# A two-layer graph kernel: the relation table of the second layer in rows of four relations instead of eight

**Profile.** How to read it: one execution, slowest core, us unless ns; L and a number is a source line. 1 busy time by engine, 2 the same in 40 slices (tenths; PEclk the granted TensorE clock), 3 DMA queues, 4 the chain that set the end, 5 groups by cost and what they waited for, 6 DMA issues and landing times.

```text
span 7914.0 us, 77431 instructions
## 1 busy us (share of the span) xinstructions
PE 5415.2 (68%) x27115; PEld 2803.9 (35%) x27148; DVE 5484.0 (69%) x8259; ACT 2058.4 (26%) x3765; POOL 5700.7 (72%) x6014
## 2 busy tenths in 40 slices
PE   0009999999999999976756555655555555555553
PEld 0005555555555555543322222222222222222223
DVE  8437766776677667765557777777777777777772
ACT  0000100110011001115633344333334333333441
POOL 5777777777777777745357777777777777777776
PEclk9999999999999999988877666666666666666665
DMA  4412222222222222228965555555555555555552
GB/s 106 115 45 52 50 58 48 48 52 56 48 48 56 51 48 48 58 56 338 396 213 165 165 165 169 166 163 165 164 165 165 167 168 164 165 163 164 165 168 61
DMA packets 392057, 995.10 MB, mean 126 GB/s; under 512 B 171574, under 2 KB 220003, under 8 KB 371060
## 3 DMA queue, kind: packets, MB, share of 16 engines
q0 software_dynamic: 244128, 525.43, 28.3%
q1 hardware_dynamic: 147539, 464.72, 15.9%
HBM read 593.27 MB, written 395.35 MB: 125 GB/s over the span
## 4 chain that ended last, share of the span: by engine, by line
PE 30%; DVE 28%; POOL 22%; DMA 10%; issue 9%; ACT 1%; DVEq 0%; POOLq 0%; SPq 0%; ACTq 0%
PE ps L1008 28%; POOL arena L708 20%; DVE arena L1560 9%; DMA arena<-layer_rows,edge_row_index 6%; DMA layer_rows<-arena 3%; DVE arena L1522 2%; DVE aggregate_nodes L1520 2%; DVE arena L1555 2%; DVE arena L1351 2%; DVE h_nodes L1359 2%; DVE arena L1335 2%; DVE ps L1327 1%; DVE h_nodes L1554 1%; POOL dst_score_at_starts L744 1%; DVE arena L1362 1%
## 5 line engine op out<-in xcount | busy, mean ns | idle before, releaser
L708 POOL DMA_INDIRECT arena<-layer_rows,edge_row_index x5508 | 5218.1, 947 | 1768.0 <-issue 1717.4
L1008 PE MATMUL ps<-arena 128*128 128x396 bf16 (+1 forms) x10752 | 2736.6, 336 | 0.0
L1008 PE MATMUL ps<-h_nodes,arena 128*128 128x396 bf16 (+1 forms) x5376 | 1806.4, 336 | 0.0
L1095 PE MATMUL ps<-arena,weights_and_zeros 128*128 128x384 bf16 (+1 forms) x2144 | 818.3, 382 | 1195.5 <-ACT aggregate_nodes L929 1195.5
L1008 PEld LDWEIGHTS ps<-arena 128*128 128x128 bf16 x10752 | 1044.1, 98 | 784.7 <-issue 18.8
L1359 DVE TENSOR_TENSOR h_nodes<-ps,h_nodes 128x429 f32<-128x429 f32 x672 | 604.9, 900 | 808.7 <-PE ps L1008 808.7
L1560 DVE COPY_PREDICATED arena<-ps,arena 128x3072 f32<-128x3072 uint32 (+2 forms) x405 | 904.1, 2232 | 29.3 <-DVE arena L1522 1.8
L1095 PE MATMUL ps<-h_nodes,weights_and_zeros 128*128 128x384 bf16 (+1 forms) x2144 | 815.5, 380 | 0.0
L1095 PE MATMUL ps<-weights_and_zeros 128*128 128x384 bf16 (+1 forms) x2144 | 808.5, 377 | 0.0
L1095 PEld LDWEIGHTS ps<-arena,weights_and_zeros 128*128 128x128 bf16 x2144 | 237.1, 111 | 1429.9 <-ACT aggregate_nodes L929 1230.9
L1008 PEld LDWEIGHTS ps<-h_nodes,arena 128*128 128x128 bf16 x5376 | 523.8, 97 | 405.5 <-issue 9.1
(11 more groups left out here) (283 smaller groups left out, 6621.1 us busy)
## 6 DMA issues: line engine op xcount, KB each, us to landing
layer_rows<-arena SPq DMA_DIRECT2D x98, 1601.5 KB, 8.2
layer_scans<-weights_and_zeros SPq DMA_DIRECT2D x134, 768.0 KB, 4.1
arena<-layer_rows,edge_row_index POOLq DMA_INDIRECT x5508
layer_scans<-arena SPq DMA_DIRECT2D x52, 1054.0 KB, 4.2
y_in_h_at_starts<-weights_and_zeros SPq DMA_DIRECT2D x52, 1023.0 KB
weights_and_zeros<-y_in_h_at_starts SPq DMA_DIRECT2D x134, 396.0 KB, 4.1
layer_rows<-weights_and_zeros SPq DMA_DIRECT2D x49, 64.0 KB
edge_row_index<-row_of_edge SPq DMA_DIRECT2D x134, 12.0 KB
```

The costliest lines, as they stand in the source:

```text
L708: pool.indirect_dma_start(tile, None, table, bass.IndirectOffsetOnAxis(ap=index, axis=0)) \
L1008: ins = nc.tensor.matmul(found[col % 2][:, 0:wide], onehot[n % 2][:, a, c * P:(c + 1) * P], tparts[i][:, a, 0:wide], start=a == 0 and i == ...
L1095: ins = nc.tensor.matmul(found1[e][:, 0:wide * D], onehot1[:, a, e * P:(e + 1) * P], rows, start=a == 0 and i == 0, stop=a == LOWS - 1 and ...
```

**Old kernel.**

| what | value |
|---|---|
| time, median of 3 runs | 7908.54 us (7907.69 to 7913.15) |
| span of the profiled execution | 7914.0 us |
| POOL (GpSimd) busy | 5700.7 us, 72% |
| DVE (VectorE) busy | 5484.0 us, 69% |
| PE (TensorE) busy | 5415.2 us, 68% |
| ACT (ScalarE) busy | 2058.4 us, 26% |
| table building | about 3580 to 4000 us of the span |
| the groups of the second layer | from there to about 7800 us |

**Computes.**

```python
def _L1_gnn_ref(h, weight, w_comp, self_loop_weight, A1_w, A1_b, A2_w, A2_b, rel_emb, src, dst, etype):
    x = h[src]                                   # (E, 32)
    y = h[dst]
    c = w_comp[etype]                            # (E, 16)
    xb = jnp.einsum('ei,bio->ebo', x, weight)
    msg = jnp.einsum('eb,ebo->eo', c, xb)
    x_hat = x @ A1_w.T + A1_b
    y_hat = y @ A2_w.T + A2_b + rel_emb[etype]
    a = jnp.tanh(jax.nn.relu(jnp.sum(x_hat * y_hat, axis=-1) / scale))
    nei = jax.ops.segment_sum(a[:, None] * msg, dst, num_segments=N)
    curr = h[src[last_e]] @ self_loop_weight
    h_new = jnp.where((in_deg > 0)[:, None], nei + curr, jnp.zeros_like(nei))
    return jax.nn.relu(h_new)

h = jnp.maximum(_layernorm(x, axis=-1), 0.0)
x = x + _L0_gnn_ref(h, attn_w, src, dst)
h = jnp.maximum(_layernorm(x, axis=-1), 0.0)
x = x + _L1_gnn_ref(h, ..., src, dst, edge_type_86)
```

**Change tried.** The constant of relations in a row, R8, goes from 8 to 4. A node then has 22 rows of 165 floats (4 + 33 + 128) in place of 11 rows of 297 (8 + 33 + 256). A PSUM bank of 16 relations fills four rows and no longer two. The last bank of 6 relations now needs two copies on VectorE: four relations, and the two left over. Row index and place in the row come from the edge type by a shift of 2 and no longer 3. In the groups, two conditional copies (of 64 and of 32 values an edge) remain of three (128, 64 and 32).

```diff
-R8 = 8
+R8, SHIFT = 4, 2
...
-        bits = [ps[:, 6, K1 * R8 + i * K1:K1 * R8 + (i + 1) * K1].bitcast(u32) for i in range(3)]
+        bits = [ps[:, 6, K1 * R8 + i * K1:K1 * R8 + (i + 1) * K1].bitcast(u32) for i in range(SHIFT)]
...
-                    act.activation(tb[:, b, 2 * q:2 * q + 2, M1:W1], ps[:, q, :].rearrange("p (r c) -> p r c", r=2),
+                    act.activation(tb[:, b, 4 * q:4 * q + 4, M1:W1], ps[:, q, :].rearrange("p (r c) -> p r c", r=4),
                                    ACT.Copy).then_inc(s_ev_act, 1)
...
-            done(v.tensor_scalar(hrow, eti, 3, None, ALU.logical_shift_right))
+            done(v.tensor_scalar(hrow, eti, SHIFT, None, ALU.logical_shift_right))
...
-                    if wide == PB * D:
-                        to, of = tb[:, b, 2 * q:2 * q + 2, M1:W1], ps[:, q, :].rearrange("p (r c) -> p r c", r=2)
-                    else:
-                        to, of = tb[:, b, 2 * q, M1:M1 + wide], ps[:, q, 0:wide]
-                    v.tensor_copy(to, of).then_inc(s_ev_dve, 1)
+                    rows, rest_of = divmod(wide, R8 * D)
+                    to, of = tb[:, b, 4 * q:4 * q + rows, M1:W1], ps[:, q, 0:rows * R8 * D]
+                    if rest_of:
+                        v.tensor_copy(tb[:, b, 4 * q + rows, M1:M1 + rest_of], ps[:, q, rows * R8 * D:wide])
+                    v.tensor_copy(to, of.rearrange("p (r c) -> p r c", r=rows)).then_inc(s_ev_dve, 1)
...
-                for i in range(2):
-                    v.tensor_scalar(bits[i][:, 0:k], rel[:, b, 0:k], R8 >> (i + 1), None, ALU.bitwise_and)
-                done(v.tensor_scalar(bits[2][:, 0:k], rel[:, b, 0:k], 1, None, ALU.bitwise_and))
+                for i in range(SHIFT):
+                    ins = v.tensor_scalar(bits[i][:, 0:k], rel[:, b, 0:k], R8 >> (i + 1), None, ALU.bitwise_and)
+                done(ins)
...
-                for i in range(3):
+                for i in range(SHIFT):
                     half = (R8 >> (i + 1)) * D
                     v.nop(nofuse=True)
                     done(v.copy_predicated(rows[:, :, M1:M1 + half], spread(bits[i][:, 0:k], [P, k, half]),
```

More of the change, by code:

```diff
@@ L74 @@
 EPS = 1e-5
-assert 2 * (GROUPS - NB + 1) == J and PB == 2 * R8 and CN % 2 == 0 and GROUPS1 % 2 == 0 and 0 < KT < K1
+assert 2 * (GROUPS - NB + 1) == J and R8 == 1 << SHIFT and PB == 4 * R8 and CN % 2 == 0 and GROUPS1 % 2 == 0 and 0 < KT < K1
 assert J == LOWS * (HIGHS - 1) + TALL and COLS0 % BATCH == 0 and 2 * BATCH <= PC - AHEAD0 + 1 and HIGHS <= NS
```

**Effect.** Change in run time: +0.23%.

The changed kernel takes 7928.62 us (median of 12 runs, 7924.1 to 7934.37) against 7911.49 us for the kernel before (12 runs, 7907.03 to 7915.39), a ratio of 1.0023 with a 95% interval of 1.0014 to 1.0031. It is slower by 17 us, 0.23%. The forecast was 7947 us with a range of 7930 to 7962: the right side, but 18 us too high, and just outside the range. The kernel before came out 3 us above the 7908.5 us that the forecast started from; as a difference the forecast was +39 us, and +17 us were measured. The profiled executions differ by 14.6 us (7914.0 and 7928.6 us). Where a run's time and its span are both known, the time is 1.8 us longer, so the profiled execution of the kernel before is some 7915.8 us, a little slower than all 12 of its runs.

A forecast was written before the change was run, and what follows sets the result against it. GpSimd's gather issue was taken to bound the group loop and stores the table stage. 7908.5 us plus 46 for the larger table minus 7 for the drain gave 7948; the prediction was 7947 us, range 7930 to 7962.

The forecast's parts named there:

- the drain: After the last gather: one copy saved in the last full group, a third in the tail, less landing; some 7 us saved.
- The main cause of the slowdown: Table stage, bound by its stores: a node stores 3,566 floats in place of 3,203, 11.3% more, costing 46 us.
- ScalarE's feature copy: Table stage: the copy doubles, at most another 0.5 us a column, hidden in ScalarE's buffer wait and the column's growth.
- The term: Table stage: 18.2 MB of added stores at 396 GB/s take 46 us.
- The next gather comes no earlier: Group loop: GpSimd's own issue sets the pace, 1.255 us a gather; without the 3.67 us copy VectorE only waits longer.
- A gather is not issued faster for fewer bytes: Group loop: rows of 660 in place of 1,188 bytes should not be issued faster; 34-float gathers take 969 ns.
- VectorE's saved time: Group loop: without the 3.67 us copy VectorE waits longer for rows to land, already 5.8 us a group.
- The counter-case: Group loop: gather issue falls with row bytes, 2% over some 2,950 gathers, 74 us, giving 7874 us; faster by over 0.2%: 4%.

**Why the prediction was wrong.**

The change makes a table row hold four relations in place of eight. The forecast was +46 us in the stage that builds the table, 0 in the group loop, and -7 us in the drain after the last gather: 7947 us. It measured 7928.62 us against 7911.49.

**The main cause of the slowdown was named rightly.** The kernel is slower because each store of the table that GpSimd later gathers from writes 3,566 floats a node in place of 3,203, in a stage that waits for its stores. The stage ends 40 us later (4046.0 in place of 4006.1 us of the span). With the changed kernel's stores cut back to 3,203 floats and everything else kept, it ends at 4006.3 us, and the kernel takes 7896.94 us where the kernel before takes 7921.34 beside it. ScalarE's feature copy, 809 in place of 507 ns, stayed hidden, as forecast.

**Its size was a little too large: 40 us, not 46.** The term divided the extra 18.2 MB by the mean rate of the stage, 396 GB/s. The stage's rate rose with the larger stores (400 GB/s from 3700 to 3900 us, 396 before). 18.2 MB in 40.2 us is 453 GB/s: the extra bytes cost less than the stage's mean byte. Whether that is a part of each store that does not grow with its bytes, or time before in which the stage did not wait for its stores (ScalarE waited 47.0 us of the stage for TensorE before and 27.0 us after), no run tells apart. The Trainium skill, in "DMA: Bandwidth & Descriptors", section "Anatomy of one DMA — SWDGE (gpsimd) path", gives a DMA a fixed part and a part of bytes / 436e9 seconds, fitted on DMAs that GpSimd issues; by that figure the extra bytes would take an estimated 42 us. The measured 40.2 us lie nearer to that than to 46; but these stores are issued by SyncE, and no run here shows their fixed part.

**"The next gather comes no earlier" failed. This is the step that put the measured time outside the range:** without what the loop gave back the kernel would have taken an estimated 7950 us (7928.6 + 22), inside it. The forecast took the group loop (GpSimd gathers table rows for 24 edges a partition at a time, VectorE works on them) as GpSimd's own pace, 1.255 us a gather, because all its idle time was labelled "issue". The mean hid two things: a gap of 0.30 us, which hardly varies, and a hold: once in 110 gathers the gap could be up to 2.4 us longer. In the kernel before 23 such holds made 20.7 us; in the changed kernel they made 0.2 us, and the stretch from the first to the last table gather shrank from 3738.6 to 3716.6 us. 40.2 - 21.9 - 6.3 us, with 2.6 us more in the rest, is the 14.6 us between the two profiled executions; the medians differ by 17.1. A second profiled execution of the changed kernel took 3720.8 us for the same stretch, with 1.4 us of holds, so the 22 us are good to some 4.

**Two parts of the change can take the holds away, and they overlap.** Without the conditional copy of 3.7 us, and nothing else changed, the kernel before has 2.7 us of holds in place of 20.7 and takes 18.7 us less (7902.62 against 7921.34 us), drain included. With gathers of 660 in place of 1,188 bytes, and nothing else changed, it has 7.3 us and takes 8.0 us less (7913.34 us). Each of these two counts of holds is from one execution that ran 10 to 12 us under its kernel's median, so the usual ones may be higher. The copy acts through time: SyncE issues the store of results and the 396 KB load of destination vectors when VectorE's group is done, and in the kernel before that load's data move from 3.5 to 1.5 us before the end of the gather ahead of a possible hold (medians). With this load cut to 16 KB, and rows and copies as they were, the holds are 1.7 us and the kernel takes 7899.43 us against 7913.28. In the changed kernel the load is issued about 9.7 us before that end and has landed 6.6 us before it; with the first copy it keeps (1.96 us) made three times over it is 4.7 us, and 6.3 us of holds return (7942.52 us, where the kernel before took 7911.07 beside it); with that copy made four times over it is 3.4 us, and there are 0.6 us (7942.96 us, beside 7932.34 of the changed kernel). More VectorE work brought fewer holds, so it is not the copying itself that holds GpSimd.

**A sharper moment stands in the DMA records.** It was found after the runs, and no run tested it. Take the instant 2.6 us before the end of the gather ahead of a possible hold, at the 26 places of each of the ten traces. Where a packet of 1 KB or more of the hardware queue (SyncE's loads and stores) or of instruction queue q8 was on its way at that instant, 72 of 79 gathers were held; where none was, 14 of 181. A us earlier or later the two cases are told apart far less well (41 of 68 held at 3.6 us, 40 of 75 at 1.6 us). In the kernel before all 23 held gathers had such a packet, and the 3 that were not held had none. It also places holds that the load cannot explain: with the load cut to 16 KB the four that are left are the four with a 16 KB instruction load on its way. And it says how short rows act: of the 26 places 13 had no packet on its way, and none of these was held.

**What stays open.** No run shows what GpSimd waits for once in 110 gathers. It is no wait of the program, since it falls inside a group. A load of instructions for GpSimd itself is not what the traces show: in the kernel before, 14 of the 23 holds have no packet of either instruction queue (q8, q14) in the 12 us ahead of them. Nor is there one rule for both row lengths: with its last copy made three times over the kernel before issues the load 1.8 us ahead and still has 10.2 us of holds, where a rule from the moment of the load alone had been expected to leave under 4 us. Of these 18 holds 10 have no packet on its way at the instant above. That DMA traffic delays something GpSimd needs at that point is argued from these runs, not shown.

**The rest of the sum held.** A gather is not issued faster for fewer bytes (946 and 947 ns). VectorE's saved time went into longer waits for rows: its idle time before the first use of them grew from 756 us to 1151 us over the kernel. The drain, the wait after the last gather, was forecast at -7 us and gave -6.3: GpSimd's last wait fell from 17.1 to 10.8 us. The counter-case, a gather whose issue falls with the row's bytes, was wrong in its mechanism but right in its place: the loop did give back part of the loss.

The Trainium skill, in "Perfetto Trace Analysis", section "DMA Instruction — SWDGE (GPSIMD)", says that the profiled end of such an instruction is the end of writing descriptors and not that of moving data. The traces agree: the busy time stayed while the time from its end to the landing of the rows went from about 1.6 to 1.3 us in the quiet part of a group.

**What to carry to other kernels.**

When an engine paces a loop, compare the gaps one by one before calling its idle time constant: here "issue" held a fixed 0.30 us and a rare hold, and work off the critical path moved the second. Faster work on an engine that does not set the pace can still pay, by shifting when loads and stores run; here it paid about 20 us, and the longer table that came with it cost 40. For added bytes in a stage bound by stores, the mean rate priced them too high here: the measured price was 13% below it. And before a cause is read from one profiled execution, see where that execution lies among the kernel's other times: three here lay 3 to 12 us below the median.

**What the runs showed of the hardware that was not expected.**

- GpSimd's indirect DMAs in a row go at 0.95 us and a gap of 0.30 us, but once in 110 a gap could be up to 2.68 us, with no semaphore of the program behind it. The 110 are exact over the whole loop in every kernel, whatever the row's length.
- Whether the gap grows depends on other DMA traffic: 20.7 us in all with a 396 KB load in flight shortly before, 1.7 us with 16 KB in its place. Over ten traces 72 of 79 such gathers were held where a packet of 1 KB or more of SyncE's loads and stores or of an instruction load was on its way 2.6 us before the end of the gather ahead, and 14 of 181 where none was.
- More work on VectorE lowered these holds twice: from 6.3 to 0.6 us (a fourth copy in place of three, short rows), and from 20.7 to 10.2 us (2.2 us more a group, long rows; the medians show no gain there).
- 98 stores of 1,783 KB in place of 1,601.5 KB cost 0.41 us each more, 453 GB/s for the added bytes at a mean of 400 GB/s for the stage.
